# Idle products in eight of TensorE's waits instead of one, with changed orders of work

## The chip, the cores and the metric

The kernel runs on the 8 cores of one Trainium2 chip, each with its own share of the batch. The metric is the time in device microseconds of the slowest core, the median of several runs. TensorE is called PE here (its weight loads PEld), VectorE DVE, ScalarE ACT, GpSimd POOL and SyncE SP.

## The reference

A layer with two half feed-forward parts around differential attention, on x of 32 sequences of 256 tokens of width 128:

```python
x = x + 0.5 * ffn(layernorm(x))
x = x + attention(layernorm(x))
x = x + 0.5 * ffn(layernorm(x))

def ffn(x):            # 8 experts of width 256, the best 2 of each token count
    scores = sigmoid(x @ gate_w.T + balance_bias)
    best, idx = top_k(scores, 2);  comb[token, idx] = best / (sum(best) + 1e-6)
    h = silu(einsum("td,ehd->teh", x, w1))
    return einsum("te,ted->td", comb, einsum("teh,edh->ted", h, w2))

def attention(x):      # 16 heads of width 8, each with two pairs of q and k
    s1, s2 = causal(rope(q1) @ rope(k1).T / sqrt(8)), causal(rope(q2) @ rope(k2).T / sqrt(8))
    out = (softmax(s1) - lam * softmax(s2)) @ v
    return rms_norm(out) * head_norm_w * 0.8 @ Wo.T + bo
```

## The kernel before

Each core has 4 sequences, that is 1024 tokens. A half feed-forward part works on blocks of 512 tokens: blocks 0 and 1 are the first half, blocks 2 and 3 the last. Its steps on PE are FXT (turn the normalised x), FG (gate logits, 8 products of 16 columns), UP, one for each expert (6 products of 512 columns, since each float is split into a high and a low part and three of the four products are kept), and DN, one for each expert (16 records of 128x128). ACT makes the normalised x (`F normalise`, `ln_normalise`), the high parts of the weights (`split`) and silu; DVE makes the low parts (`split`, L835), the gate's choice and adds each expert's output (L786).

Attention goes by sequence, 0 to 3: XT (turn x), QK, V, then S, 12 tiles of scores for the maxima only, which DVE reduces (L912); NM, the turn of the maxima (L1082), which ACT, DVE (`max left`, L919) and POOL (`max low`) take apart into three bf16 parts that SP writes out and reads back as rows beside q; then T, 12 tiles of turned scores, with the maxima already taken off, of which ACT takes the exponential (L686); O, the weighing of v (L1038); NT, OT and OP, the turns of the output and its last product.

Each engine runs its steps in an order that is written out by hand: the table `PLANS` has one line of steps for each engine ("S 1 0" is tile 0 of step S of sequence 1). `plan` hands out the 8 PSUM banks round robin in the order of PE's line, and `freed` says which semaphore sets a bank free. Every step then waits on semaphores for its own data. `BUSY` is a second table: before a step that it names, PE makes so many idle products, each of the identity with itself into the bank of the step (two records in the trace). They stand after the wait for the bank and ahead of the step's wait for its data:

```python
free(step)
buf = banks(step.kind, step.i, step.u)
for _ in range(idle_products.get((step.kind, step.i, step.u), 0)):
    mm(buf[:, 0:P], ident[:], ident[:])
```

The first transfers are issued by SP in this order: x of block 0, gate_w, the four chunks of w1 (256 KB each, `split 0 1` to `split 0 4` wait for one each; `split 0 0` is gate_w's), the four of w2, x of block 1, and the attention's weights. The w1 chunks lie where later the tile `prob_sb` is, and have that name in the trace.

Of the kernel before, what the change touches and what calls it, by code (L numbers as in the profile page):

```python
# [77 lines left out]
FXT 0 0, FG 0 0, UP 0 0, UP 0 1, UP 0 2, UP 0 3, UP 0 4, DN 0 0, DN 0 1, DN 0 2, DN 0 3, DN 0 4, FXT 1 0, UP 0 5, UP 0  # L78
6, UP 0 7, FG 1 0, DN 0 5, DN 0 6, DN 0 7, UP 1 0, UP 1 1, UP 1 2, UP 1 3, XT 0 0, UP 1 4, QK 0 0, QK 0 1, V 0 0, XT 1
0, DN 1 0, DN 1 1, QK 1 0, QK 1 1, DN 1 2, V 1 0, DN 1 3, DN 1 4, S 0 0, S 0 1, S 0 2, S 0 3, S 0 4, UP 1 5, S 0 5, UP  # L80
1 6, S 0 6, S 0 7, S 0 8, S 0 9, S 0 10, S 0 11, S 1 0, UP 1 7, S 1 1, NM 0 0, DN 1 5, S 1 2, S 1 3, S 1 4, DN 1 6, DN
1 7, T 0 0, S 1 5, T 0 1, T 0 2, S 1 6, T 0 3, S 1 7, T 0 4, T 0 5, T 0 6, O 0 0, S 1 8, S 1 9, O 0 1, S 1 10, T 0 7,
S 1 11, T 0 8, XT 2 0, NM 1 0, T 0 9, T 0 10, QK 2 0, QK 2 1, T 0 11, O 0 2, O 0 3, V 2 0, XT 3 0, T 1 0, NT 0 0, T 1
1, QK 3 0, T 1 2, T 1 3, QK 3 1, T 1 4, T 1 5, O 1 0, T 1 6, T 1 7, O 1 1, S 2 0, T 1 8, S 2 1, T 1 9, S 2 2, S 2 3, T
1 10, T 1 11, S 2 4, S 2 5, S 2 6, S 2 7, S 2 8, O 1 2, S 2 9, O 1 3, S 2 10, S 2 11, OT 0 0, NT 1 0, OP 0 0, NM 2 0,
S 3 0, S 3 1, S 3 2, S 3 3, V 3 0, T 2 0, S 3 4, T 2 1, S 3 5, T 2 2, T 2 3, S 3 6, S 3 7, T 2 4, T 2 5, S 3 8, S 3 9,
O 2 0, S 3 10, S 3 11, OT 1 0, T 2 6, O 2 1, NM 3 0, T 2 7, T 2 8, T 2 9, T 2 10, OP 1 0, T 2 11, O 2 2, O 2 3, T 3 0,
# [8 lines left out]
0 2, DN 0 3, DN 0 4, FXT 1 0, set up 0 0, FG 1 0, lambda 0 0, DN 0 5, DN 0 6, DN 0 7, LN stats 0 0, F gate 1 0, LN
shift 0 0, LN stats 1 0, F gate 1 1, F gate 1 2, XT 0 0, F gate 1 3, LN shift 1 0, F gate 1 4, F gate 1 5, QK 0 0, QK
0 1, F gate 1 6, XT 1 0, DN 1 0, DN 1 1, V 0 0, QK 1 0, QK 1 1, V 1 0, DN 1 2, DN 1 3, DN 1 4, S 0 0, S 0 1, S 0 2, S
0 3, S 0 4, S 0 5, S 0 6, S 0 7, S 0 8, S 0 9, S 0 10, S 0 11, max left 0 0, S 1 0, S 1 1, S 1 2, DN 1 5, S 1 3, DN 1
6, S 1 4, DN 1 7, S 1 5, S 1 6, S 1 7, LN stats 2 0, LN shift 2 0, S 1 8, S 1 9, S 1 10, S 1 11, XT 2 0, max left 1 0,  # L100
LN stats 3 0, QK 2 0, QK 2 1, LN shift 3 0, V 2 0, XT 3 0, NT 0 0, QK 3 0, QK 3 1, ms 0 0, S 2 0, S 2 1, S 2 2, S 2 3,
S 2 4, S 2 5, S 2 6, S 2 7, S 2 8, S 2 9, S 2 10, S 2 11, OP 0 0, max left 2 0, NT 1 0, S 3 0, S 3 1, ms 1 0, S 3 2, S
3 3, V 3 0, S 3 4, S 3 5, S 3 6, S 3 7, S 3 8, S 3 9, S 3 10, S 3 11, max left 3 0, OP 1 0, F stats 2 0, F shift 2 0,
NT 2 0, FXT 2 0, ms 2 0, FG 2 0, F gate 2 0, F gate 2 1, F gate 2 2, F gate 2 3, F gate 2 4, F gate 2 5, F gate 2 6,
NT 3 0, OP 2 0, ms 3 0, DN 2 0, DN 2 1, DN 2 2, OP 3 0, F stats 3 0, F shift 3 0, DN 2 3, DN 2 4, FXT 3 0, DN 2 5, DN
# [5 lines left out]
0 3, UP 0 4, F normalise 1 0, FXT 1 0, set up 0 0, UP 0 5, UP 0 6, UP 0 7, F exp 1 0, lambda 0 0, UP 1 0, normalise 0
0, UP 1 1, XT 0 0, UP 1 2, UP 1 3, UP 1 4, normalise 1 0, XT 1 0, high 0 0, high 0 1, mid 0 0, mid 0 1, high 1 0, high
1 1, mid 1 0, mid 1 1, UP 1 5, UP 1 6, UP 1 7, NM 0 0, max mid 0 0, T 0 0, T 0 1, T 0 2, T 0 3, T 0 4, T 0 5, T 0 6, O
0 0, normalise 2 0, O 0 1, T 0 7, T 0 8, XT 2 0, NM 1 0, max mid 1 0, T 0 9, T 0 10, T 0 11, high 2 0, normalise 3 0,
# [1039 lines left out]
```

## Time and profile before

| | us |
|---|---|
| median of 3 runs (lowest, highest) | 237.03 (236.75, 237.75) |
| the profiled execution | 237.09 |
| its span, core 7, the slowest | 235.4 |
| PE busy, share of the span | 211.8, 90% |
| DVE | 159.6, 68% |
| ACT | 125.4, 53% |
| POOL | 83.2, 35% |

The profile shows one execution on its slowest core; a busy PE is not PE at its peak, since its time for one instruction depends on the clock that it was granted. The chain of work that ended last is made of PE for 62% of the span and of DVE for 20%.

### The profile page before, as it was taken

What the parts mean: (1) busy time and instruction counts of PE and PEld (TensorE: products, weight loads), DVE (VectorE), ACT (ScalarE), POOL (GpSimd) and SP (SyncE); (2) the same over time, 40 slices, a digit from 0 to 9 for tenths busy, and PEclk for the clock granted to TensorE, in tenths of its full rate; (3) what the DMA queues carried; (4) which work ended last, traced back from release to release, by engine and by line L of the source; (5) the groups of instructions that cost most, each with busy time, mean ns of one, the idle gap of its engine ahead of it and who ended that gap; (6) DMA issues with size and microseconds to landing.
All of it is one profiled execution on the core that took longest, in us unless ns stands there. A gap on an engine that the chain in (4) does not pass through costs nothing.

```text
span 235.4 us, 6107 instructions; the slowest of 8 cores (231.3 to 235.4 us)
## 1 busy us (share of the span) xinstructions
PE 211.8 (90%) x2380; PEld 177.6 (75%) x2380; DVE 159.6 (68%) x488; ACT 125.4 (53%) x176; POOL 83.2 (35%) x87
## 2 busy tenths in 40 slices
...
PEclk9859999999999799999999997999999999999999
...
DMA packets 13488, 12.23 MB, mean 52 GB/s; under 512 B 1814, under 2 KB 12136, under 8 KB 13416
## 3 DMA queue, kind: packets, MB, share of 16 engines
...
HBM read 4.30 MB, written 0.75 MB: 21 GB/s over the span
## 4 chain that ended last, share of the span: by engine, by line
PE 62%; DVE 20%; issue 6%; POOL 4%; DMA 3%; ACT 2%; SPq 0%; DVEq 0%; ACTq 0%; POOLq 0%
PE psum_ps L945 54%; DVE nmax_sb L912 16%; PE psum_ps L1038 5%; POOL rrms_sb L583 2%; DVE xs_sb L786 2%; PE psum_ps L949 2%; DMA xs_sb<-x 2%; DMA qs_sb<-max_rows 1%; ACT prob_sb L686 1%; ACT f_xn_sb L409 1%; DMA max_rows<-nmax_t_sb 1%; PE psum_ps L1082 1%; POOL f_rstd_sb L395 0%; DVE f_stats_sb L382 0%; ACT nmax_t_sb L708 0%
## 5 line engine op out<-in xcount | busy, mean ns | idle before, releaser
L945 PE MATMUL psum_ps<-w_sb,h_sb 128*128 128x128 f32 x512 | 59.5, 276 | 0.0
L945 PEld LDWEIGHTS psum_ps<-w_sb,h_sb 128*128 128x128 f32 x512 | 58.7, 193 | 0.5
L912 DVE TENSOR_REDUCE nmax_sb<-psum_ps 128x4 f32<-128x1024 f32 (+1 forms) x48 | 55.5, 1215 | 4.3 <-PE psum_ps L945 4.1
L686 ACT ACTIVATE prob_sb<-psum_ps 128x1024 f32<-128x1024 f32 x48 | 46.6, 1024 | 18.2 <-PE psum_ps L945 17.3
L678 ACT ACTIVATE h_sb<-psum_ps 128x1024 f32<-128x1024 f32 x32 | 32.3, 1025 | 32.7 <-PE psum_ps L945 32.5
L786 DVE SCALAR_TENSOR_TENSOR xs_sb<-psum_ps,comb_sb,xs_sb 128x128 f32<-128x128 f32 x128 | 35.9, 343 | 17.4 <-PE psum_ps L945 16.4
L945 PE MATMUL psum_ps<-f_xt_high_sb,w_high_sb 128*128 128x512 f32 x64 | 27.8, 434 | 1.3 <-DVE nmax_sb L912 1.3
L945 PE MATMUL psum_ps<-f_xt_high_sb,w_low_sb 128*128 128x512 f32 x64 | 26.4, 412 | 0.0
L945 PE MATMUL psum_ps<-f_xt_low_sb,w_high_sb 128*128 128x512 f32 x64 | 26.3, 410 | 0.0
L1038 PE MATMUL psum_ps<-prob_sb,v_sb 128*32 128x128 f32 (+1 forms) x512 | 23.9, 329 | 1.4 <-DVE nmax_sb L912 0.8
L945 PE MATMUL psum_ps<-qs_sb,kd_sb 64*128 64x256 bf16 (+1 forms) x256 | 19.1, 252 | 5.7 <-DMA qs_sb<-max_rows 3.2
L945 PE MATMUL psum_ps<-kd_sb,qs_sb 64*128 64x128 bf16 (+1 forms) x256 | 19.2, 252 | 5.3 <-DVE nmax_sb L912 2.9
L583 POOL TENSOR_TENSOR rrms_sb<-ms_eps_sb,minus_halves_sb 128x32 f32<-128x32 f32 x4 | 21.8, 5438 | 3.6 <-DVE ms_eps_sb L928 3.6
L1038 PEld LDWEIGHTS psum_ps<-prob_sb,v_sb 128*32 128x32 f32 x512 | 14.5, 109 | 9.5 <-issue 1.4
L945 PEld LDWEIGHTS psum_ps<-kd_sb,qs_sb 64*128 64x128 bf16 x256 | 9.2, 97 | 11.4 <-DVE nmax_sb L912 6.1
L945 PEld LDWEIGHTS psum_ps<-qs_sb,kd_sb 64*128 64x128 bf16 x256 | 9.1, 97 | 10.1 <-issue 4.8
L945 PEld LDWEIGHTS psum_ps<-f_xt_high_sb,w_high_sb 128*128 128x128 f32 x64 | 12.7, 198 | 4.8 <-DVE nmax_sb L912 1.9
L945 PE MATMUL psum_ps<-hide_sb,eye_sb 64*128 64x128 bf16 (+1 forms) x192 | 15.7, 241 | 0.0
L945 PE MATMUL psum_ps<-hide_t_sb,eye_sb 64*128 64x128 bf16 (+1 forms) x192 | 15.7, 241 | 0.0
L945 PEld LDWEIGHTS psum_ps<-f_xt_high_sb,w_low_sb 128*128 128x128 f32 x64 | 12.6, 197 | 3.2
L945 PEld LDWEIGHTS psum_ps<-f_xt_low_sb,w_high_sb 128*128 128x128 f32 x64 | 12.8, 199 | 2.5
L892 DVE SCALAR_TENSOR_TENSOR turned_sb<-psum_ps,bqk_sb,rope_sb 128x256 f32<-128x256 f32 x32 | 13.0, 477 | 1.7 <-PE psum_ps L945 1.7
...
## 6 DMA issues: line engine op xcount, KB each, us to landing
...
prob_sb<-w SPq DMA_DIRECT2D x4, 256.0 KB, 8.4
w_sb<-w SPq DMA_DIRECT2D x4, 256.0 KB, 8.3
xs_sb<-x SPq DMA_DIRECT2D x2, 256.0 KB, 6.0
...
rope_sb<-rope SPq DMA_DIRECT2D x1, 256.0 KB, 6.7
```

What stands on the lines that cost most here:

```text
L409: last = nc.scalar.activation(m.xn[:, t], x[:, t], ACT.Identity, bias=m.shift[:, t:t + 1], scale=m.rstd[:, t:t + 1])
L583: nc.gpsimd.tensor_tensor(rrms[:], ms_eps[:], minus_halves[:], ALU.pow).then_inc(rrms_ready, 1)
L678: nc.scalar.activation(h[:, m % NH].rearrange("p k t -> p (k t)"), got, ACT.Silu).then_inc(silu_ready, 1)
L686: nc.scalar.activation(prob[:, u % NP], got, ACT.Exp, scale=SCALE).then_inc(prob_ready, 1)
L786: last = nc.vector.scalar_tensor_tensor(out=x[:, t], in0=got[:, t * D:(t + 1) * D], scalar=comb[:, n % NCOMB, t, e:e + 1], in1=x[:, t], op ...
L892: last = nc.vector.scalar_tensor_tensor(out=turned[:, u, n, c * S:(c + 1) * S], in0=got[:, (2 * n + c) * S:(2 * n + c + 1) * S], scalar=bq ...
L912: nc.vector.tensor_reduce(nmax[:, b, :, h0:h0 + 512 // width], got.rearrange("p (s h k) -> p s h k", s=2, k=width), AX.X, ALU.max, negate= ...
L945: return nc.tensor.matmul(out, lhs, rhs, start=start, stop=stop)
L949: last = nc.tensor.transpose(buf[:, t * P:(t + 1) * P], source(t), ident[:])
L1038: last = nc.tensor.matmul(buf[2 * VC * i:2 * VC * (i + 1), b * P:S], v[:, k, b, pair, j:j + 2].rearrange("p a c -> p (a c)"), p, start=(j ...
L1082: last = nc.tensor.transpose(buf[0:HS, b * P:(b + 1) * P], nmax[:, b].rearrange("p s h -> p (s h)"), ident[:])
```

## The change

Only the strings `PLANS` and `BUSY` differ. `BUSY` names eight steps instead of one, with 50 products instead of 14, and the order of steps changes on PE, DVE, ACT and POOL; SP's line stays. Steps, their number and their shapes are the same, except for the idle products.

```diff
-BUSY = """FXT 0 0 14"""
+BUSY = """FXT 0 0 18, FG 0 0 5, S 0 0 2, NM 0 0 9, S 2 0 2, NM 2 0 3, S 3 0 5, T 2 0 6"""
...
     "ACT": """
-F normalise 0 0, split 0 0, split 0 1, FXT 0 0, split 0 2, split 0 3, split 0 4, F exp 0 0, UP 0 0, UP 0 1, UP 0 2, UP
...
+split 0 0, split 0 1, F normalise 0 0, FXT 0 0, split 0 2, split 0 3, F exp 0 0, UP 0 0, UP 0 1, UP 0 2, UP 0 3, split
...
     "POOL": """
-F rstd 0 0, F rstd 1 0, masks 0 0, set up 0 0, LN rstd 0 0, LN rstd 1 0, rotate 0 0, rotate 0 1, left 0 0, left 0 1,
...
+F rstd 0 0, masks 0 0, set up 0 0, F rstd 1 0, LN rstd 0 0, LN rstd 1 0, rotate 0 0, rotate 0 1, left 0 0, left 0 1,
```

On PE the moved steps are these: DN 0 0 to DN 0 2 stand ahead of UP 0 4; UP 1 5 to UP 1 7 stand among the S 0 tiles instead of around their end; DN 1 5 is ahead of S 0 11; NM 0 follows S 0 11 at once; V 1 is among the S 1 tiles; O 1 1 comes after S 2 0 and S 2 1; V 3 and NM 2 come ahead of OP 0 and NT 1; FXT 2 is ahead of T 3 0. On DVE the statistics of sequence 3 come ahead of XT 2, and LN stats 2 and LN shift 2 have the tile S 1 7 between them.

ScalarE in the first turn, as a piece of the difference (L409 is `F normalise`, L643 the splits, L670 the high part of the turned x, L673 the gate's exponential):

```order
 L634 UNCONDITIONAL_BRANCH
-L409 ACT_TABLE_LOAD
-L409 ACTIVATE f_xn_sb<-xs_sb,f_shift_sb,f_rstd_sb 128x128 x4
+L643 ACT_TABLE_LOAD
 L643 ACTIVATE gate_ws_sb<-gate_w_sb 128x8
 L643 ACTIVATE w_high_sb<-prob_sb 128x512
+L409 ACTIVATE f_xn_sb<-xs_sb,f_shift_sb,f_rstd_sb 128x128 x4
 L670 ACTIVATE f_xt_high_sb<-psum_ps 128x512
-L643 ACTIVATE w_high_sb<-prob_sb 128x512 x3
+L643 ACTIVATE w_high_sb<-prob_sb 128x512 x2
 L673 ACTIVATE ez_sb<-nz_sb 128x32
```

The normalise has moved behind the split of the first chunk of w1, which waits for that chunk's transfer.

TensorE around NM 0 (L1082), before. The products of `f_xt` and `w` are UP 1 7, those of `kd` with `qs` and of `hide` are tiles of scores and their masks, `w_sb<-h_sb` is a DN:

```order
L945 MATMUL psum_ps<-f_xt_high_sb,w_high_sb 128x512
L945 MATMUL psum_ps<-f_xt_low_sb,w_high_sb 128x512
L945 MATMUL psum_ps<-f_xt_high_sb,w_low_sb 128x512
L945 MATMUL psum_ps<-kd_sb,qs_sb 128x128 x8
L945 MATMUL psum_ps<-hide_sb,eye_sb 128x4x64 x4
L1082 MATMUL psum_ps<-ident_sb,nmax_sb 32x128 x2
L945 MATMUL psum_ps<-w_sb,h_sb 128x128 x8
```

The last three rows of UP 1 7 and the tile S 1 1 stand directly ahead of the turn of the maxima. The same place now:

```order
L945 MATMUL psum_ps<-w_sb,h_sb 128x128 x8
L945 MATMUL psum_ps<-kd_sb,qs_sb 128x256 x4
L945 MATMUL psum_ps<-hide_sb,eye_sb 128x2x64 x4
L945 MATMUL psum_ps<-ident_sb 128x128 x9
L1082 MATMUL psum_ps<-ident_sb,nmax_sb 32x128 x2
L945 MATMUL psum_ps<-kd_sb,qs_sb 128x128 x8
L945 MATMUL psum_ps<-hide_sb,eye_sb 128x4x64 x4
```

The turn now comes after the last tile of S 0 and nine idle products, and the tiles of S 1 after it.

VectorE from the last maxima of S 2 to the first of S 3, before (L919 is `max left 2`, L818 to L823 are NT 1, L931 is OP 0, L902 is V 3):

```order
L912 TENSOR_REDUCE nmax_sb<-psum_ps 128x2x2 x8
L931 TENSOR_TENSOR xs_sb<-psum_ps,o_sb 128x256
L919 TENSOR_TENSOR nmax_left_sb<-psum_ps,nmax_t_sb 32x256
L818 RECIPROCAL rsum_sb<-psum_ps 128x64
L820 TENSOR_TENSOR rsum_w_sb<-rsum_sb,stream_w_sb 128x64
L823 TENSOR_TENSOR o_w_sb<-psum_ps,rsum_w_sb 128x512
L912 TENSOR_REDUCE nmax_sb<-psum_ps 128x2x4 x2
```

And now:

```order
L912 TENSOR_REDUCE nmax_sb<-psum_ps 128x2x2 x8
L919 TENSOR_TENSOR nmax_left_sb<-psum_ps,nmax_t_sb 32x256
L818 RECIPROCAL rsum_sb<-psum_ps 128x64
L820 TENSOR_TENSOR rsum_w_sb<-rsum_sb,stream_w_sb 128x64
L823 TENSOR_TENSOR o_w_sb<-psum_ps,rsum_w_sb 128x512
L931 TENSOR_TENSOR xs_sb<-psum_ps,o_sb 128x256
L902 TENSOR_TENSOR v_sb<-psum_ps,bv_sb 128x8x2x8 x2
L912 TENSOR_REDUCE nmax_sb<-psum_ps 128x2x4 x3
```

OP 0 has moved behind NT 1, and V 3 from among the maxima of S 3 to ahead of them.

## Rows read from the trace of the kernel before

**Rows 1.** Spans: us from first to last instruction, mean granted TensorE clock.
```profile
core 0: 233.4 us, clock 0.971
...
core 7: 235.4 us, clock 0.971
```
**Rows 2.** Page, part 2: granted TensorE clock in 40 slices, in tenths.
```profile
PEclk9859999999999799999999997999999999999999
```
**Rows 3.** Windows, core 7: PE, PEld, DVE, ACT, POOL busy (instructions), clock, DMA, GB/s.
```profile
10.50:17.20 6.70, 6.15 (x19) 5.19 (x20) 4.86 (x25) 4.43 (x6) 0.00 (x0) 0.50 1.08 360
```
**Rows 4.** Timeline of PE, core 7, first turn: start, duration, instruction, [idle before <-releaser].
```profile
1.80 5.88 PE L945 MATMUL psum_ps<-ident_sb 128*128 128x128 f32 x28 [1.80 <-POOL ident_sb L538]
...
11.05 0.38 PE L945 MATMUL psum_ps<-gate_ws_sb,f_xt_high_sb 128*128 128x16 f32 x1 [1.41 <-DVE f_xt_low_sb L864]
...
12.78 0.77 PE L945 MATMUL psum_ps<-f_xt_high_sb,w_high_sb 128*128 128x512 f32 x1
...
17.19 0.44 PE L945 MATMUL psum_ps<-f_xt_low_sb,w_high_sb 128*128 128x512 f32 x1
...
21.91 9.09 PE L945 MATMUL psum_ps<-w_sb,h_sb 128*128 128x128 f32 x80
```
**Rows 5.** Core 7: issue of w1's first chunk, its microseconds to landing, the normalise.
```profile
1.83 0.43 SPq L431 DMA_DIRECT2D prob_sb<-w  x1
...
prob_sb<-w SPq DMA_DIRECT2D x1, 256.0 KB, 6.7
...
7.28 1.65 ACT L409 ACTIVATE f_xn_sb<-xs_sb,f_shift_sb,f_rstd_sb 128x128 f32<-128x128 f32 x4 [5.20 <-DVE f_shift_sb L401]
```
**Rows 6.** Timeline of ACT on core 0: the normalise, the first chunk's split.
```profile
6.63 1.65 ACT L409 ACTIVATE f_xn_sb<-xs_sb,f_shift_sb,f_rstd_sb 128x128 f32<-128x128 f32 x4 [4.54 <-DVE f_shift_sb L401]
...
8.72 0.63 ACT L643 ACTIVATE w_high_sb<-prob_sb 128x512 fp32r<-128x512 f32 x1 [0.35 <-DMA prob_sb<-w]
```
**Rows 7.** Timeline of DVE, core 7: max left 0, statistics of sequence 2, V 3.
```profile
82.52 0.41 DVE L919 TENSOR_TENSOR nmax_left_sb<-psum_ps,nmax_t_sb 32x256 f32<-32x256 f32 x1 [2.17 <-ACT nmax_t_sb L708]
...
95.08 0.48 DVE L382 BATCH_NORM_STATS2 a_stats_sb<-xs_sb 128x6 f32<-128x128 f32 x2
...
95.94 0.17 DVE L389 TENSOR_SCALAR a_var_eps_sb<-a_mean_var_sb 128x2 f32<-128x2 f32 x1
96.94 0.16 DVE L401 SCALAR_TENSOR_TENSOR a_shift_sb<-a_mean_var_sb,a_rstd_sb 128x2 f32<-128x2 f32 x1 [0.82 <-POOL a_rstd_sb L395]
...
143.14 0.48 DVE L902 TENSOR_TENSOR v_sb<-psum_ps,bv_sb 128x128 f32<-128x128 f32 x2
```
**Rows 8.** Timeline of DVE on core 1: max left 0.
```profile
81.62 0.41 DVE L919 TENSOR_TENSOR nmax_left_sb<-psum_ps,nmax_t_sb 32x256 f32<-32x256 f32 x1 [0.97 <-ACT nmax_t_sb L708]
```
**Rows 9.** Timeline of PE, core 7: O 1 1 and S 2 0.
```profile
119.56 1.51 PE L1038 MATMUL psum_ps<-prob_sb,v_sb 128*32 128x256 f32 x32
121.00 0.40 PE L945 MATMUL psum_ps<-kd_sb,qs_sb 64*128 64x128 bf16 x8
```
**Rows 10.** Core 7, S 2 and S 3: maxima on DVE; the window's busy times and clock.
```profile
121.66 13.67 DVE L912 TENSOR_REDUCE nmax_sb<-psum_ps 128x8 f32<-128x1024 f32 x12 [2.51 <-PE psum_ps L945]
...
152.32 2.36 DVE L912 TENSOR_REDUCE nmax_sb<-psum_ps 128x4 f32<-128x1024 f32 x2 [0.21 <-PE psum_ps L945]
...
138.07:154.68 16.61, 13.13 (x236) 10.37 (x236) 14.94 (x17) 7.61 (x9) 8.85 (x6) 0.90 0.03 8
```
**Rows 11.** Timeline of PE, core 7: T 3 0 and FXT 2.
```profile
163.05 0.40 PE L945 MATMUL psum_ps<-qs_sb,kd_sb 64*128 64x256 bf16 x4 [0.83 <-DMA qs_sb<-max_rows]
...
165.19 0.60 PE L949 MATMUL psum_ps<-ident_sb,f_xn_sb 128*128 128x128 f32 x4
```
**Rows 12.** DMA issues of core 2: the first chunk of w1, us to landing.
```profile
prob_sb<-w SPq DMA_DIRECT2D x1, 256.0 KB, 3.6
```
**Rows 13.** Timeline of DVE, core 7, near max low 1.
```profile
103.98 0.44 DVE L389 TENSOR_SCALAR a_var_eps_sb<-a_mean_var_sb 128x2 f32<-128x2 f32 x1
```
**Rows 14.** Timeline of POOL, core 7: max low 1.
```profile
103.73 0.66 POOL L624 TENSOR_TENSOR nmax_t_sb<-nmax_left_sb,nmax_t_sb 32x256 bf16<-32x256 f32 x1 [6.83 <-ACT nmax_t_sb L711]
```

More of the change, by code:

```diff
@@ L77 @@
     "PE": """
[L78 to L87, printed above, removed]
@@ L96 @@
[L96 to L105, printed above, removed]
@@ L107 @@
+1 0, S 3 3, S 3 4, S 3 5, S 3 6, S 3 7, S 3 8, S 3 9, S 3 10, S 3 11, OP 1 0, max left 3 0, F stats 2 0, F shift 2 0,
+FXT 2 0, NT 2 0, ms 2 0, FG 2 0, F gate 2 0, F gate 2 1, F gate 2 2, F gate 2 3, F gate 2 4, F gate 2 5, F gate 2 6,
+OP 2 0, NT 3 0, ms 3 0, DN 2 0, DN 2 1, DN 2 2, DN 2 3, DN 2 4, OP 3 0, F stats 3 0, F shift 3 0, DN 2 5, DN 2 6, FXT
+3 0, DN 2 7, FG 3 0, F gate 3 0, F gate 3 1, F gate 3 2, F gate 3 3, F gate 3 4, F gate 3 5, F gate 3 6, DN 3 0, DN 3
 1, DN 3 2, DN 3 3, DN 3 4, DN 3 5, DN 3 6, DN 3 7
@@ L109 @@
     "ACT": """
-F normalise 0 0, split 0 0, split 0 1, FXT 0 0, split 0 2, split 0 3, split 0 4, F exp 0 0, UP 0 0, UP 0 1, UP 0 2, UP
[L111 to L114, printed above, removed]
@@ new lines @@
+0, normalise 2 0, T 0 6, XT 2 0, O 0 1, NM 1 0, T 0 7, max mid 1 0, T 0 8, T 0 9, T 0 10, T 0 11, high 2 0, normalise
+3 0, high 2 1, O 0 2, O 0 3, XT 3 0, mid 2 0, T 1 0, T 1 1, mid 2 1, T 1 2, T 1 3, T 1 4, T 1 5, T 1 6, O 1 0, T 1 7,
+O 1 1, high 3 0, T 1 8, T 1 9, T 1 10, T 1 11, high 3 1, mid 3 0, mid 3 1, O 1 2, O 1 3, OT 0 0, NM 2 0, max mid 2 0,
+T 2 0, T 2 1, T 2 2, T 2 3, T 2 4, T 2 5, O 2 0, OT 1 0, T 2 6, T 2 7, NM 3 0, T 2 8, max mid 3 0, T 2 9, T 2 10, T 2
+11, F normalise 2 0, O 2 1, O 2 2, O 2 3, FXT 2 0, T 3 0, T 3 1, T 3 2, T 3 3, T 3 4, O 3 0, T 3 5, T 3 6, T 3 7, T 3
```

47 lines of the change are left out of this document (31 added, 16 removed).

## The prediction

> **What bounds the kernel now.** I read four views, in this order. The spans of the cores come first: the metric is the slowest core, 235.4 us on core 7, with core 0 at 233.4 [rows 1]. The median of the runs is 237.03, the profiled execution itself took 237.09, so 1.69 us lie around its span; I sum against 237.09 and see no difference to the median. The second view is the page's line of granted clocks [rows 2]: TensorE runs at its full level, 2.4 GHz, nearly everywhere, and below it in three places, near the start, at a third and at 60% of the span. In the first of them the clock stands at 0.50, 1.2 GHz, for 6.70 us [rows 3]. What an instruction loses there is in the rows of the first turn [rows 4]: the first expert products follow each other every 0.43 us until 17.19 (10 starts from 12.78 to 17.19) and every 0.236 us after it (20 from 17.19 to 21.91). The third view is PE's timeline before each fall: before the gate products it waited 1.41 us for VectorE's part of the turned x [rows 4], and before the other two falls for VectorE's maxima. The fourth is VectorE's timeline of the score stages: there the maxima (L912) run back to back, and PE waits for them. So PE bounds the start, the middle and the end; VectorE bounds S 0/S 1 and S 3.
>
> **The change, part by part.** Fifty idle products now stand in eight places, where 14 stood in one. A product is two records; 28 records took 5.88 us at the low level [rows 4], 0.21 each, and a record of the same shape and type at the high level takes 9.09/80 = 0.114. The 36 new products are thus 72 records, 8.2 us of PE time, all of it free only while PE waits anyway.
>
> *First turn.* The longer row of 18 ends near 1.80 + 36×0.21 = 9.4. The other edit is on ScalarE: the normalise that PE waits for now stands behind both splits, and so behind a transfer. On core 7 the first chunk of w1 was issued at 1.83 and took 6.7 us, to 8.53 [rows 5]; a split lasts 0.6, so the normalise starts at 9.16 where it started at 7.28: 1.88 later, and so do the turn and the gate's operands (11.05 to 12.93). For that, the products of expert 0, whose split used to come after, lose nothing. After the turn stand five products, 10 records. At the low level they take 2.1 us where the wait is 1.41: 0.7 too many. At the high level they take 1.14 and fit. How much the clock rises earlier decides the rest. Before, 10 expert products took 4.41 us at the low level, 2.05 more than at the high one, as if the row had begun at 12.78 + 2.05 = 14.83 at full speed. If the products hold the level up, the row begins after eight gate records at about 0.114, at 12.93 + 0.92 = 13.85, at full speed, a gain of 1.0; if the gate still runs low and the ten records overshoot, it stands 0.5 worse. I take 0 on core 7, between the two. Core 0 is hit harder, since its normalise started at 6.63 and its chunk was there only at 8.72 [rows 6], so that it goes to 9.35, 2.72 later. With the same two ends its row moves by +0.7 to +3.7; I take +2.0, which brings it to 235.4, level with core 7. So the slowest core gains nothing here: 0, with ends −2.9 (the chunk early on all cores) and +1.7 (core 0 at its bad end).
>
> *S 0 and S 1.* The turn of the maxima used to stand behind one score tile of S 1 and six expert products. It now follows the last maximum, after nine products. VectorE's wait of 2.17 for it goes [rows 7], and so does 0.82 before the shift of sequence 2, as a maximum is put between; one V of 0.48 comes in from S 3 [rows 7]. Sum −2.51 on VectorE. Nine products take 2.05 at the high level, and PE has room for them while VectorE ends its last maxima. Expert products that are moved ahead cost nothing as long as VectorE is behind. Core 1, whose clock didn't fall there, waited 0.97 only [rows 8], so 1.2 of the 2.17 is the clock's; if the level falls in spite of the products, the gain on VectorE is −1.3. Further on, S 2 moves ahead of the weighing of sequence 1 (1.51 long, 1.44 to the next start), but two more turned tiles (their score products at least 0.40 each, as the tile at 121.00) and two products (0.46) stand before it [rows 9]: −0.2. Against that, the statistics of sequence 3 now stand ahead of XT 2 on VectorE; those of sequence 2 run from 95.08 to 96.11 [rows 7], so up to 1.0, of which I take 0.6. I take **−2.1** (−2.7, with nothing lost at XT 2, to −0.9, with the level down).
>
> *S 3.* NT 1 is now behind NM 2, OP 0 and V 3 on PE, and OP 0 and V 3 ahead of the first maxima on VectorE. So S 3 starts later than before: V's 0.48 and, as I put it, 1.0 for PE's detour, with both together 1.5. But the stretch from 138.07 to the end of the last maximum, 152.32 + 2.36 = 154.68, is 16.61 us, and VectorE is busy for 14.94 of it; a maximum takes 13.67/12 = 1.14, so twelve of them alone are 13.7. The other 1.67 are waits for PE, whose clock stands at 0.90 on the mean there [rows 10]. V is out of the stretch and the waits should go: −2.1 there against +1.5 at its start. I take **−0.6** (−1.6 to +0.6). Three, five and six products (NM 2, S 3, T 2) take 0.7, 1.1 and 1.4; VectorE's and ScalarE's round trips of NM 2 cover them. If that cover is gone they cost that.
>
> *FXT 2* moves ahead of T 3 0, where PE waits 0.83 for the rows of maxima. Its four turns take 0.60 [rows 11]. **−0.5** (−0.8 to 0). From there on PE is nearly full to the end, and nothing covers or gives back.
>
> *The rest* (down products ahead of up products, mid and low parts, masks on GpSimd between its two rstd) moves work that is needed microseconds later: 0. SP's order isn't touched.
>
> Sum: 0 − 2.1 − 0.6 − 0.5 = −3.2, so 237.09 − 3.2 = **233.9 us**. The terms' ends, taken independent of each other, give 232.0 to 235.8 for this case.
>
> **The rivals.**
> *The first turn pays.* The chunk lands before 6.6 on the cores that matter, so the normalise doesn't move and the level rises early: −2.9 more, **231.0**. For it: landings differ between the cores, 3.6 us on core 2 [rows 12] against 6.7 on core 7; against: cores 0 and 7 both had theirs late.
> *No change.* Core 0's end of +1.7 becomes the slowest core's, S 0 keeps only its lower end, −0.9, the late start of S 3 eats its own gain, and FXT brings −0.5: 237.09 + 0.3 = **237.4**. For it: the delay on ScalarE is certain where the chunk is late.
> *Slower: idle products that aren't covered.* Every product stands in PE's order, and PE can't skip it if the data is already there. 72 records at 0.114 are 8.2 us; if two thirds of them, 5.5, delay work, and the gains are as above, the time is 237.09 − 3.2 + 5.5 = **239.4** (238.3 to 241.6). It passes the time before from 3.2 us uncovered on, and the bound of slower from 4.3. Against it: in each of the waits before, PE stood longer than the row put there, but for FG's.
> *VectorE and GpSimd get in each other's way.* The masks on GpSimd now run beside the first splits of VectorE. In the trace a VectorE step (L389) that lasts 0.17 at 95.94 [rows 7] took 0.44, from 103.98 to 104.42 [rows 13], while GpSimd's low part of the maxima ran from 103.73 to 104.39 [rows 14]. If two steps on the way to the gate wait up to 0.66 each, the first turn loses 1.3: **235.2**. The Trainium skill, page "SBUF — State Buffer", section "Who interferes with whom", states such a rule: VectorE and GpSimd share a pair of SBUF ports as an exclusive lock, so that a VectorE instruction with two SBUF inputs waits for a whole GpSimd instruction that reads SBUF, or the other way round. By that rule the splits, which read two SBUF tiles, would wait for the masks' selects, though not for memsets that only write; the stretched step above is in keeping with a wait until GpSimd's end.
>
> **How the numbers follow.** Forecast 0.55; the first turn pays 0.15; ports 0.05; no change 0.17; uncovered products 0.08. What a measurement can tell from no change is some 0.5%, 1.2 us: 235.85 to 238.2. Forecast, first turn and ports are below it: faster 0.75, same 0.17, slower 0.08. The predicted time is the forecast's. The range goes from 230.8, the first-turn case with a little below it, to 236.9, which holds the forecast's upper end, the ports and half of "no change"; left out are the slower case and the other half, 0.16.
>
> **What would show it.** In the changed profile: the normalise at L409 starting at 9.2 on core 7 and 9.4 on core 0; the granted clock at full level around 78 us and 143 us; no wait of VectorE before the first max left (L919), where 2.17 stood; the last maximum of S 3 some 2.5 us before 154.7; FXT 2's turns ahead of 162. Wrong would be: PE rows of idle products followed at once by work whose data had long been there; a level that falls as before; or a first expert row that begins at full speed before 12.

## The result and the profile after

The changed kernel takes 234.64 us (median of 6, 233.2 to 235.9) against 237.28 for the kernel before beside it; the ratio is 0.990 with a 95% interval of 0.988 to 0.992. The forecast was 233.9. A second set of runs gave 234.58 and 0.986 (0.981 to 0.991). Ratios and means of spans leave disturbed executions out.

The spans of the cores in the profiled execution (235.41 us) answer to [rows 1]; columns as there:

```profile
core 0: 229.1 us, clock 0.999
...
core 2: 233.4 us, clock 0.985
...
core 5: 233.0 us, clock 0.985
core 6: 231.3 us, clock 0.991
core 7: 232.9 us, clock 0.985
```

Before, all cores lay between 231.3 and 235.4. Now there are two kinds: three at 233 with a clock of 0.985, the others between 229 and 231. The time is that of the slowest, so it shows less than the mean core gained: over all executions 233.75 us before (20 executions, run with the first experiments) and 230.33 after (6), 3.4 us, of which 2.6 arrive. The profiled execution is a bad one of its kind: its mean span is 231.2. Of the other five, four have one core at 0.985, each time the slowest (232.4 to 234.2), and one has none.

The line of granted clocks on the page (of core 2, the slowest) answers to [rows 2], and below it the chain that ended last, by engine:

```profile
PEclk9959999999999999999999999999999999999999
...
PE 70%; DVE 11%; DMA 6%; issue 4%; POOL 4%; ACT 2%; SPq 1%; DVEq 0%; ACTq 0%; POOLq 0%
```

The falls at a third and at 60% of the span are gone; the one in the first turn is there still, on this core. DVE's share of the chain has gone from 20% to 11%, and the first chunk of w1 is in it now as a DMA.

*The late cores.* ACT and PE of core 7 in the first turn (start, duration, instruction, what it waited for), against [rows 4] and [rows 5]:

```profile
8.72 0.63 ACT L643 ACTIVATE w_high_sb<-prob_sb 128x512 fp32r<-128x512 f32 x1 [4.33 <-DMA prob_sb<-w]
9.26 1.63 ACT L409 ACTIVATE f_xn_sb<-xs_sb,f_shift_sb,f_rstd_sb 128x128 f32<-128x128 f32 x4
...
10.95 0.66 PE L949 MATMUL psum_ps<-ident_sb,f_xn_sb 128*128 128x128 f32 x4 [3.23 <-ACT f_xn_sb L409]
11.44 1.77 PE L945 MATMUL psum_ps<-ident_sb 128*128 128x128 f32 x10
13.01 0.38 PE L945 MATMUL psum_ps<-gate_ws_sb,f_xt_high_sb 128*128 128x16 f32 x1
...
14.74 0.77 PE L945 MATMUL psum_ps<-f_xt_high_sb,w_high_sb 128*128 128x512 f32 x1
...
19.04 0.39 PE L945 MATMUL psum_ps<-f_xt_low_sb,w_high_sb 128*128 128x512 f32 x1
```

The chunk lands near 8.7, so the normalise starts at 9.26 (7.28 before), and PE waits 3.23 us, since its 36 records ended at 7.7: the first 15 starts are 0.21 us apart and the last 20 are 0.11, so the level had risen under them, and the row was shorter than at the low level. Then the clock falls to 0.5 (1.2 GHz) from 12.1 to 18.9, and the first expert product starts at 14.74 instead of 12.78.

*The early cores.* Core 0, whose chunk was late before [rows 6], has it early now:

```profile
5.61 0.63 ACT L643 ACTIVATE w_high_sb<-prob_sb 128x512 fp32r<-128x512 f32 x1 [1.58 <-DMA prob_sb<-w]
6.57 1.65 ACT L409 ACTIVATE f_xn_sb<-xs_sb,f_shift_sb,f_rstd_sb 128x128 f32<-128x128 f32 x4 [0.33 <-DVE f_shift_sb L401]
...
11.25 0.48 PE L945 MATMUL psum_ps<-f_xt_high_sb,w_high_sb 128*128 128x512 f32 x1
```

No fall, and 11.25 at the high level instead of 11.80 at the low one. When the chunk lands belongs to the execution, not to the core. These cores have a wait that was not there before. DVE, POOL and PE of core 0:

```profile
12.22 3.81 DVE L748 TENSOR_SCALAR rest_sb<-ez_sb 128x32 f32<-128x32 f32 x1 [0.37 <-ACT ez_sb L673]
...
12.44 3.55 POOL L609 MEMSET qs_sb<- 128x2048 uint32 x2
...
23.80 0.47 PE L945 MATMUL psum_ps<-f_xt_high_sb,w_high_sb 128*128 128x512 f32 x1 [1.36 <-DVE w_low_sb L835]
```

VectorE's step at L748 takes 3.81 us (0.18 on core 7 before) and ends at 16.03, just after GpSimd's memset at 15.99. Behind it on VectorE stand the rest of the choice, the statistics of block 1 and the low part of chunk 2 (counted from 0: `split 0 3`, the weights of UP 0 4 and UP 0 5), for which PE waits 1.36 us. The memset is only a part of that: those statistics started at 18.20 and their x had landed at 17.37, so without the memset they could have started 0.8 us earlier.

*The score stages*, on VectorE of core 7, answer to [rows 7] and [rows 10]; the last row is the window's busy times, as there:

```profile
72.51 9.14 DVE L912 TENSOR_REDUCE nmax_sb<-psum_ps 128x4 f32<-128x1024 f32 x8 [0.39 <-PE psum_ps L945]
...
82.60 0.40 DVE L919 TENSOR_TENSOR nmax_left_sb<-psum_ps,nmax_t_sb 32x256 f32<-32x256 f32 x1
...
95.69 0.15 DVE L401 SCALAR_TENSOR_TENSOR a_shift_sb<-a_mean_var_sb,a_rstd_sb 128x2 f32<-128x2 f32 x1
...
138.48:152.67 14.19, 12.72 (x234) 9.54 (x234) 14.15 (x16) 7.77 (x10) 8.69 (x6) 1.00 0.02 6
```

The waits of 2.17 and 0.82 are gone, and S 3 is 14.15 of 14.19 us busy where it was 14.94 of 16.61. A wait has come in, too: within S 0 VectorE now waits 0.39 us for PE, which does UP 1 5 and UP 1 6 among the tiles of S 0; it is 0.39 to 0.42 on all eight cores, and before there was none. PE at NM 0, at FXT 2 and at T 3 0 (against [rows 11]):

```profile
79.60 2.27 PE L945 MATMUL psum_ps<-ident_sb 128*128 128x128 f32 x18
81.71 0.39 PE L1082 MATMUL psum_ps<-ident_sb,nmax_sb 128*32 128x128 f32 x2
...
159.75 0.63 PE L949 MATMUL psum_ps<-ident_sb,f_xn_sb 128*128 128x128 f32 x4
161.21 0.39 PE L945 MATMUL psum_ps<-qs_sb,kd_sb 64*128 64x256 bf16 x4 [0.83 <-DMA qs_sb<-max_rows]
```

FXT 2 stands ahead of T 3 0. The wait for the rows of maxima is 0.83 as before: FXT 2 didn't fill it.

The stages, worked out from starts and ends in the timelines of all cores (mean of the 8 in one profiled execution each, us). "Old first half, turn first" is the fastest kernel of the experiments:

| stage | before | changed | orders alone | products alone | old first half, turn first |
|---|---|---|---|---|---|
| start to first maximum of S 0 | 65.65 | 65.81 | 66.58 | 63.76 | 62.87 |
| to the last of S 0 | 13.69 | 14.14 | 13.94 | 13.69 | 14.15 |
| to the last of S 1 | 21.40 | 19.06 | 19.12 | 22.94 | 19.06 |
| to the first of S 2 | 19.91 | 19.99 | 19.85 | 20.48 | 19.99 |
| to the last of S 2 | 13.67 | 13.89 | 14.24 | 13.67 | 13.89 |
| to the first of S 3 | 2.74 | 3.99 | 4.07 | 2.67 | 3.99 |
| to the last of S 3 | 16.24 | 14.19 | 14.20 | 15.26 | 14.19 |
| to the first exponential of T 3 | 8.76 | 8.96 | 8.98 | 8.69 | 8.83 |
| to the last of T 3 | 12.81 | 12.46 | 12.47 | 12.81 | 12.47 |
| to the end | 58.96 | 58.70 | 58.72 | 58.95 | 58.72 |

The first line varies between executions: in a second profile of the changed kernel, with two late cores instead of three, it is 64.86, less than before. The other stages repeat there within about 0.1 us.

### The profile page after: what moved, and what is told of

Its sections match the earlier page's. It is cut to its first block, busy times and chain, and to the rows that moved or that the text cites. A ratio compares the mean times of both kernels' runs of the same rounds, so it can differ in the third digit from the quotient of the medians.

```text
span 233.4 us, 6239 instructions; the slowest of 8 cores (229.1 to 233.4 us)
## 1 busy us (share of the span) xinstructions
PE 215.4 (92%) x2452; PEld 182.6 (78%) x2452; DVE 159.8 (68%) x488; ACT 124.1 (53%) x176; POOL 83.2 (36%) x87
## 4 chain that ended last, share of the span: by engine, by line
PE 70%; DVE 11%; DMA 6%; issue 4%; POOL 4%; ACT 2%; SPq 1%; DVEq 0%; ACTq 0%; POOLq 0%
PE psum_ps L945 61%; DVE nmax_sb L912 9%; PE psum_ps L1038 6%; DMA prob_sb<-w 3%; PE psum_ps L949 2%; POOL rrms_sb L583 2%; DMA kd_sb<-parts_sb 2%; DMA qs_sb<-max_rows 1%; DVE xs_sb L786 1%; DMA max_rows<-nmax_t_sb 1%; SPq L488 1%; ACT f_xn_sb L409 1%; ACT prob_sb L686 1%; ACT h_sb L678 0%; PE psum_ps L1082 0%
## 5 line engine op out<-in xcount | busy, mean ns | idle before, releaser
L945 PE MATMUL psum_ps<-w_sb,h_sb 128*128 128x128 f32 x512 | 60.2, 275 | 0.5 <-DVE nmax_sb L912 0.5
L945 PE MATMUL psum_ps<-f_xt_high_sb,w_low_sb 128*128 128x512 f32 x64 | 25.8, 403 | 0.0
L945 PE MATMUL psum_ps<-kd_sb,qs_sb 64*128 64x128 bf16 (+1 forms) x256 | 18.4, 245 | 4.3 <-DVE nmax_sb L912 2.3
L945 PE MATMUL psum_ps<-qs_sb,kd_sb 64*128 64x256 bf16 (+1 forms) x256 | 18.0, 244 | 2.3 <-DVE nmax_sb L912 1.6
L395 POOL TENSOR_TENSOR a_rstd_sb<-a_var_eps_sb,a_minus_half_sb 128x2 f32<-128x2 f32 x4 | 2.8, 701 | 44.1 <-DVE a_var_eps_sb L389 44.1
L945 PE MATMUL psum_ps<-ident_sb 128*128 128x128 f32 x100 | 15.1, 310 | 1.8 <-POOL ident_sb L538 1.8
L945 PEld LDWEIGHTS psum_ps<-kd_sb,qs_sb 64*128 64x128 bf16 x256 | 8.4, 94 | 9.7 <-issue 3.6
L945 PEld LDWEIGHTS psum_ps<-ident_sb 128*128 128x128 f32 x100 | 13.9, 220 | 2.2 <-POOL ident_sb L538 1.8
L945 PEld LDWEIGHTS psum_ps<-f_xt_high_sb,w_high_sb 128*128 128x128 f32 x64 | 12.6, 197 | 3.1 <-issue 0.6
L945 PE MATMUL psum_ps<-hide_sb,eye_sb 64*128 64x128 bf16 (+1 forms) x192 | 15.0, 234 | 0.0
L945 PE MATMUL psum_ps<-hide_t_sb,eye_sb 64*128 64x128 bf16 (+1 forms) x192 | 15.0, 234 | 0.0
```

Of the source, the lines that this page charges most:

```text
L395: nc.gpsimd.tensor_tensor(m.rstd[:], m.var_eps[:], m.minus_half[:], ALU.pow).then_inc(m.rstd_ready, 1)
L945: return nc.tensor.matmul(out, lhs, rhs, start=start, stop=stop)
```

## The experiments

All times against the kernel before on the same chip; the experiments ran on three chips, on which the kernel before has mean spans of 233.75, 233.81 and 233.53. The mean span is over the cores and the executions that count (how many in brackets), the clock likewise.

| kernel | ratio to before (95%) | mean span | clock |
|---|---|---|---|
| before | 1 | 233.75 (20) | 0.973 |
| changed | 0.990 (0.988 to 0.992) | 230.33 (6) | 0.997 |
| changed, again | 0.986 (0.981 to 0.991) | 230.23 (5) | 0.997 |
| orders alone | 0.996 (0.994 to 0.999) | 232.51 (9) | 0.980 |
| products alone | 0.992 (0.990 to 0.993) | 232.92 (5) | 0.996 |
| turn first | 0.987 (0.983 to 0.990) | 230.60 (6) | 0.997 |
| set up later | 0.993 (0.990 to 0.997) | 231.12 (7) | 0.997 |
| turn products only | 0.996 (0.994 to 0.998) | 232.69 (8) | 0.987 |
| turn first, split early | 0.984 (0.980 to 0.988) | 230.00 (6) | 0.999 |
| old first half | 0.974 (0.972 to 0.976) | 228.47 (5) | 0.999 |
| old first half, turn first | 0.973 (0.971 to 0.975) | 228.32 (5) | 0.999 |
| the same, turn products only | 0.987 (0.984 to 0.990) | 230.65 (6) | 0.990 |
| the same, 14 products | 0.993 (0.990 to 0.996) | 231.46 (12) | 0.983 |
| the same, turn products and NM 0 | 0.983 (0.978 to 0.988) | 229.51 (5) | 0.993 |

**Orders alone.**

```diff
-BUSY = """FXT 0 0 18, FG 0 0 5, S 0 0 2, NM 0 0 9, S 2 0 2, NM 2 0 3, S 3 0 5, T 2 0 6"""
+BUSY = """FXT 0 0 14"""
```

> The changed kernel with its new orders, but with the old 14 idle products ahead of FXT 0 and no others. Theory, that the clock is what the products buy: the granted clock falls again to 0.5 near 78 us and near 140 us on most cores. VectorE's wait before max left 0 is then above 1 us instead of about 0.6, and S 3 waits for PE by about 1.5 us more; with the first turn low for longer, the time is 236.0 to 237.5, close to the kernel before. Rival, that the orders carry the gain and the products are decoration: 234.3 to 235.0, the changed kernel's time.

The time was as the theory said (0.996 of 237.72 is 236.8), but mostly not for its reason. In the profile the level fell after the first turn on one core only, and the table shows the gains of S 1 and S 3 in full (19.12 and 14.20). PE of core 2 waits at NM 0 for as long as nine products would last:

```profile
81.36 0.38 PE L1082 MATMUL psum_ps<-ident_sb,nmax_sb 128*32 128x128 f32 x2 [2.13 <-DVE nmax_sb L912]
```

What moved the two stages in this execution is the order. Over all executions the clock is 0.980 against 0.997, but that doesn't show what the products of the score stages do: in the profile the level was low in the first turn on all eight cores, for 3.4 to 10.2 us, against three in the changed kernel's, and that is nearly all that the clock lost there.

**Products alone.** The kernel before, with the changed kernel's `BUSY`.

```diff
-BUSY = """FXT 0 0 14"""
+BUSY = """FXT 0 0 18, FG 0 0 5, S 0 0 2, NM 0 0 9, S 2 0 2, NM 2 0 3, S 3 0 5, T 2 0 6"""
```

> The kernel before in all its orders, with the changed kernel's eight rows of idle products. Theory, that products help only where PE would wait anyway: nine products ahead of NM 0 stand here behind a tile of S 1, an expert and another tile, when the maxima have long been taken, so that they delay max left 0 by up to 2.0 us and give back up to 1.2 by the clock; the first turn, with the normalise early as it was, gains 1 to 2 us on the late cores, and S 3 gains 1 by the clock. Together 236 to 237.5, so about half of the 2.6 us at best. Rival, that the products alone are the change: 234.3 to 235.

As expected: the first turn gains 1.9 us in the mean, S 3 1.0, and S 1 loses 1.5, since nine products stand in front of a turn whose data is there. The time, 235.89, is just below the theory's range. VectorE of core 4, where the level held, waits 2.99 for it; on the one core of the kernel before whose level held it was 0.97 [rows 8]:

```profile
80.59 0.41 DVE L919 TENSOR_TENSOR nmax_left_sb<-psum_ps,nmax_t_sb 32x256 f32<-32x256 f32 x1 [2.99 <-ACT nmax_t_sb L708]
```

The difference of 2.02 is the length of nine products (18 records at 0.114 are 2.05). On the four other cores the level fell near 75 us all the same, and S 1 took up to 23.71.

Orders and products alone bring 1.2 and 0.8 us of mean span, together 3.4; the loss in S 1 is of the size of what the sum lacks. At NM 0 the products cost nothing where the new order leaves PE waiting.

**Turn first.**

```diff
     "ACT": """
-split 0 0, split 0 1, F normalise 0 0, FXT 0 0, split 0 2,
+split 0 0, F normalise 0 0, FXT 0 0, split 0 1, split 0 2,
...
     "DVE": """
-masks 0 0, F stats 0 0, split 0 0, F shift 0 0, split 0 1, FXT 0 0,
+masks 0 0, F stats 0 0, split 0 0, F shift 0 0, FXT 0 0, split 0 1,
```

> The changed kernel, but in the first turn ScalarE does the normalise and the high part of the turned x ahead of the first w1 chunk's split, and VectorE the low part of the turned x ahead of its split. Theory, that the slow cores of the changed kernel (2, 5 and 7 in the profile: 232.9 to 233.4 us against 229.1 to 231.3) are those whose first chunk lands near 8.7 us and that lose the clock while PE waits 3.3 us for the normalise: on every core the normalise starts near 6.5 to 7.7, the gate's products near 10.3 to 11.3, no core is at the low level after 7 us for more than one stretch, all spans are 229 to 231.5, and the time is 231.3 to 233. Rival, that those cores are late for another reason, or that the splits behind the turn now hold up the first expert products: 234 to 235.5.

The late cores are gone from the profile, as the theory said: the first expert products start between 11.4 and 12.6 us on all cores, and the slowest core is at 232.2. But the time, 234.12, is in the rival's range: the ratio moved little, from 0.990 and 0.986 to 0.987, and the mean span is 0.3 us worse. Every core has the other wait now, and the step at L748 is 4.20 us long on core 0. PE there:

```profile
25.28 0.47 PE L945 MATMUL psum_ps<-f_xt_high_sb,w_high_sb 128*128 128x512 f32 x1 [1.78 <-DVE w_low_sb L835]
```

**Set up later.**

```diff
     "POOL": """
-F rstd 0 0, masks 0 0, set up 0 0, F rstd 1 0,
+F rstd 0 0, F rstd 1 0, masks 0 0, set up 0 0,
```

> The changed kernel with GpSimd's old order: the masks and the set up after both rstd, as before. Theory, that VectorE's step at L748, 3.81 us long on core 0 where it took 0.18 in the kernel before, is held by the memset at L609 that ends at the same moment (15.99 and 16.03): it takes under 0.3 us on all cores, PE's wait of 1.3 to 1.9 us for w_low ahead of UP 0 4 on cores 0, 4 and 6 goes, and those cores' spans shrink by 1.0 to 1.9 us. The late cores 2, 5 and 7, where that step took 0.6, gain 0.5 at most, so the time, that of the slowest core, falls by 0 to 0.5: 234.1 to 234.8. Rival, that the long record is a quirk of the trace and PE waits for the choice of the experts for its own length: spans as in the changed kernel.

The step at L748 is 0.18 us long on all cores: GpSimd's work beside it had held it. But PE's wait ahead of UP 0 4 is still there on four cores. DVE, POOL and PE of core 0:

```profile
12.81 0.18 DVE L748 TENSOR_SCALAR rest_sb<-ez_sb 128x32 f32<-128x32 f32 x1 [0.78 <-ACT ez_sb L673]
...
18.68 0.87 DVE L382 BATCH_NORM_STATS2 f_stats_sb<-xs_sb 128x6 f32<-128x128 f32 x4 [3.44 <-DMA xs_sb<-x]
...
22.03 1.91 DVE L739 CAST top_atf_sb<-top_at_sb 128x4 f32<-128x4 uint32 x1
...
22.55 1.37 POOL L547 MEMSET v_sb<- 128x1536 f32 x1
...
26.35 0.67 PE L945 MATMUL psum_ps<-f_xt_high_sb,w_high_sb 128*128 128x512 f32 x1 [3.73 <-DVE w_low_sb L835]
```

The statistics of block 1 wait for their x, which landed at 18.7 here, and the low part of chunk 2 stands behind them. And the hold by GpSimd has moved rather than gone: another of its memsets (L547, to 23.92) now runs beside the second half of the choice, and a CAST of 128x4 that takes 0.17 us in the changed kernel takes 1.91 on all eight cores, to just after that memset's end. From the start of the statistics to that of the low part it is 6.85 us on core 0, where it was 4.77 in the changed kernel. So the late x and GpSimd's memsets both hold up that low part, and moving one memset away let the x and another memset show. The time, 236.74, is above the range expected, and the mean span 0.8 us above the changed kernel's; whether the moved hold is all of that isn't shown. (The profiled spans, 230.7 in the mean, are shorter only beside the changed kernel's profile with three late cores; in its second profile they are 230.1.)

**Turn first, split early.**

```diff
     "DVE": """
-FG 0 0, F gate 0 0, F gate 0 1, F gate 0 2, F stats 1 0, ... F gate 0 6, split 0 3, split 0 4,
+FG 0 0, split 0 3, F gate 0 0, F gate 0 1, F gate 0 2, F stats 1 0, ... F gate 0 6, split 0 4,
```

> The first-turn kernel (normalise and turned x ahead of the first chunk's split) with one more step moved: VectorE makes the low part of chunk 2 right after the gate's logits, ahead of the choice and of the statistics of block 1, which wait for x of block 1. Theory, that all cores of the first-turn kernel waited 1.2 to 2.4 us ahead of UP 0 4 because this low part stood behind those: the wait is under 0.3 us, the time from the first expert product to S 0 falls from 53.1 to 51.3 to 51.9 us, the spans are 228 to 230, the time 231.5 to 233. Rival, that the next late thing, the normalise of block 1 or the choice of experts, takes its place: 53 us as before, time 233.5 to 235.

On core 0 the wait ahead of UP 0 4 is gone, and the next late thing, the normalise of block 1, takes much of its place:

```profile
25.56 0.63 PE L949 MATMUL psum_ps<-ident_sb,f_xn_sb 128*128 128x128 f32 x4 [1.19 <-ACT f_xn_sb L409]
```

From the first expert product to S 0 it is 52.8 us in the mean, 0.3 less than in "turn first" and not the 1.2 to 1.8 expected; the rival was right on the stage. The time, 232.8, is in the theory's range, but the mean span is only 0.6 us below that of "turn first". This stage explains half of it, and in the profiles the other half lies ahead of the first expert product (11.74 instead of 12.04).

**Old first half, and the same with the turn first.** The orders of the kernel before up to UP 1 0 on PE, DVE, ACT and POOL, all else as changed; the second also has the turned x ahead of the first chunk's parts.

```diff
     "ACT": """
-split 0 0, split 0 1, F normalise 0 0, FXT 0 0, split 0 2, split 0 3, F exp 0 0, ...
+F normalise 0 0, split 0 0, split 0 1, FXT 0 0, split 0 2, split 0 3, split 0 4, F exp 0 0, ...
...
-F normalise 0 0, split 0 0, split 0 1, FXT 0 0,
+F normalise 0 0, split 0 0, FXT 0 0, split 0 1,
```

> The changed kernel, but with the kernel before's order of the first block up to UP 1 0 on all four engines; all 50 products stay. Theory: the reorder of the first block costs, by the late chunk and the late low part, and the first products are what gains there. With the old order and the products, the time to the first maximum of S 0 was 63.8 us in the mean of the cores (53.4 + 12.3 in the kernel before, 52.7 + 13.1 in the changed one); the rest of the changed kernel takes 165.4. So spans of 229.2 in the mean, slowest core 230.5, time 231.8 to 233. Rival, that the new order of the first block is needed for what follows: time 234 to 236.

> The same with the high and low parts of the turned x ahead of those of the first w1 chunk. It takes away what is left of the wait for a late chunk: cores with the chunk at 8.7 us gain up to 0.5 us, the others lose up to 0.4, because the first expert product waits for a split that comes later. Time within 0.6 us of the kernel with the old order of the first block: 231.5 to 233. Rival, that a late chunk is what makes the slowest core there too: 0.8 us or more faster than it.

Both came out faster than expected: 231.29 and 230.94 us, ratios of 0.974 and 0.973. The new order of the first block was a loss, of 1.9 us in the mean span and more in the slowest core, since with the old order the eight cores lie close together. In the second kernel's profile they lie between these two:

```profile
core 0: 229.0 us, clock 0.999
...
core 6: 227.8 us, clock 0.998
```

This version beats both kernels, the one before by 6 us and the changed one by more than 3.

**Fewer products**, on the changed kernel and on this one:

```diff
-BUSY = """FXT 0 0 18, FG 0 0 5, S 0 0 2, NM 0 0 9, S 2 0 2, NM 2 0 3, S 3 0 5, T 2 0 6"""
+BUSY = """FXT 0 0 18, FG 0 0 5"""
```

> The changed kernel with idle products ahead of FXT 0 (18) and FG 0 (5) alone; the other six places, 27 products, have none. With the orders alone the stages from the last maximum of S 0 on took as long as in the changed kernel (S 0's end to S 1's end 19.0 us against 19.0, S 3 14.20 against 14.19), so the theory is now that the later products bring next to nothing: the stages stay within 0.5 us of the changed kernel's, the granted clock falls near 80 or 140 us on one core in eight at most, and the time is 234.2 to 235.2. Rival, that they hold the level up there in most runs: it falls on several cores at 78 to 84 or 140 to 147 us, and the time is 235.5 to 236.5.

> The fastest kernel so far (old order of the first block, turned x ahead of the first chunk's parts, 50 products; 230.9 us, spans 228.3 in the mean) with the idle products ahead of FXT 0 and FG 0 alone. In the changed kernel the same cut gave 236.3, but there one write of the maxima's rows also took 2.9 to 3.2 us where it takes 1.7 otherwise. Theory, that the 27 later products keep the level up near 80, 140 and 160 us on about one core in two: spans in the mean 229.2 to 230, slowest core 231 to 232, time 232.5 to 234. Rival, that the slow write made that run and the later products bring nothing: 230.7 to 231.4.

My revised theory, that the later 27 products bring next to nothing, fell: 0.996 against 0.990 on the changed kernel, as the rival said, and 2.3 us of mean span on the faster one (230.65 against 228.32, more than the theory there had). More than half of that is the clock. It fell near 80 us on four of eight cores, and near 140 or 160 on four. Core 1 (window, busy times of PE, PEld, DVE, ACT and POOL, clock):

```profile
77.78:84.61 6.83, 6.83 (x49) 5.89 (x44) 4.94 (x6) 1.66 (x2) 0.66 (x1) 0.50 0.05 14
```

Where the level is down for 6.8 us, as here, S 1 ends 21.68 us after S 0, for 3.4 us (core 0) 20.15, and where it holds 19.00: the long fall takes 2.7 us, more than the stage had gained (21.40 to 19.06). Another part, about 1 us, is a slow transfer. From the last maximum to T 3 it took 9.8 us in the mean of the five cores whose level held there, instead of 8.83, since the fourth write of the rows of maxima took up to twice as long. DMA of core 0 in its first half, 152.5 to 154.3 us, and in its second, 154.3 to 156.1 (queue: packets, MB, share; issues with us to landing):

```profile
q1 hardware_dynamic: 45, 0.05, 9.8%
q8 instruction: 1, 0.02, 5.5%
q14 instruction: 1, 0.01, 1.1%
...
max_rows<-nmax_t_sb SPq DMA_DIRECT2D x1, 48.0 KB, 3.4
...
q1 hardware_dynamic: 3, 0.00, 1.3%
```

And the same write with all 50 products, 152.3 to 154.1 us:

```profile
q1 hardware_dynamic: 48, 0.05, 10.2%
q14 instruction: 1, 0.01, 1.3%
...
max_rows<-nmax_t_sb SPq DMA_DIRECT2D x1, 48.0 KB, 1.6
```

In the slow case a packet of 0.02 MB on the queue q8, which the page calls "instruction", runs in the middle of the write, and three of the write's 48 packets come after the others. In the three kernels with the slow write, those with 23 and 32 products, such a packet starts 0.2 to 0.7 us into it on all eight cores, and it takes 2.39 to 3.35 us; in the eleven other profiles none starts in its first 1.3 us on any core, and it takes 1.55 to 1.93. That the three packets wait behind the code is inferred from this; no run moved the code alone.

```diff
-BUSY = """FXT 0 0 18, FG 0 0 5, S 0 0 2, NM 0 0 9, S 2 0 2, NM 2 0 3, S 3 0 5, T 2 0 6"""
+BUSY = """FXT 0 0 14"""
```

> The same kernel with the 14 products ahead of FXT 0 of the kernel before and no others. Against the run beside it, it tells what the 9 added products of the first turn bring. Theory: the level falls near 10 us on most cores, as in the kernel before (8 of 8 were low there for 3.4 to 6.9 us), worth 1 to 2 us of the first expert products: time 234 to 235.5. Rival, that the gain of the first turn is not the clock but the order: within 0.5 us of the run beside it.

The ratio is 0.993, and all eight cores are low in the first turn, for 3.4 or 6.8 us (in the kernel before it was seven of them). From the start to S 0 it takes 65.20 us, 2.3 more than with the nine added products: nine products of the first turn bring about as much as the 27 later ones. (This kernel has no slow write, so the mean spans of the two, 231.46 and 230.65, differ by less.)

```diff
-BUSY = """FXT 0 0 18, FG 0 0 5, S 0 0 2, NM 0 0 9, S 2 0 2, NM 2 0 3, S 3 0 5, T 2 0 6"""
+BUSY = """FXT 0 0 18, FG 0 0 5, NM 0 0 9"""
```

> The same kernel with products ahead of FXT 0, FG 0 and NM 0 (18, 5 and 9) alone. Theory, that of the later six places NM 0 matters most, since PE waits there longest for VectorE: no core falls near 80 us, one in three at most near 140 or 160, time 231 to 232.5, so at least half of the later products' gain. Rival, that NM 0 brings nothing without the others: the time of the kernel with the first turn's products alone, 232.5 to 234.

By the stages it is as the theory said: no core falls near 80, S 1 ends 18.97 us after S 0 on all of them, and three of eight fall near 140. The time, 232.97, is above the theory's range and in the rival's. At 229.51 the mean span is half-way between 230.65 and 228.32, and it has the slow write too.

**The changed kernel again.**

> The changed kernel itself once more, on the same chip as its neighbours: 234 to 235.5 us, ratio 0.985 to 0.993. In the one or two executions whose trace is at hand, the slowest cores are those whose first w1 chunk lands after 8 us and whose first expert product comes after 14 us. Rival: the slowest cores have an early chunk, and are slow by a wait ahead of UP 0 4 or later.

The two slowest cores of its profile are 4 and 2, with 232.8 and 231.3 us; in both the first chunk's split starts at 8.86 and the first expert product near 15 us. The rival is out for these executions. ACT on core 4:

```profile
8.86 0.63 ACT L643 ACTIVATE w_high_sb<-prob_sb 128x512 fp32r<-128x512 f32 x1 [4.04 <-DMA prob_sb<-w]
9.40 1.63 ACT L409 ACTIVATE f_xn_sb<-xs_sb,f_shift_sb,f_rstd_sb 128x128 f32<-128x128 f32 x4
```

## Why the prediction was right, and where it was not

The time, 234.64 against 233.9, lies in the range, and the sign is right. That it came so near is in part luck: the gains of the later stages came out near the sum, while the first turn, taken as nothing for the slowest core, made the first expert product of the three slowest cores 1.5 to 2.0 us later than before, and how many cores it makes late changes from execution to execution. By its steps, with the means of the eight cores in the two profiles:

- **S 0 and S 1: −2.1 forecast, −1.8 measured.** S 1 and the way to S 2 gained 2.3 (21.40 + 19.91 to 19.06 + 19.99). On core 7 the stretch to S 1's end lost 2.52, where 2.51 was summed (the V of 0.48 in that sum is V 1, which comes from ahead of S 0 and not from S 3). But S 0 itself lost 0.45 (13.69 to 14.14): expert products moved ahead were to cost nothing as long as VectorE is behind, and VectorE waits 0.39 for them. The share given to the clock was right for the kernel before, where S 1 took 20.28 on the one core whose level held and about 21.5 on the others. What was wrong is the step that without the products the level falls there: with the orders alone it held on seven of eight cores in the profiled execution. The lower end, −0.9 with the level down, holds for a fall of 3.4 us (S 1 at 20.01 and 20.15), but was too good for one of 6.8: then S 1 takes 21.68, and nothing is gained.
- **S 3: −0.6 forecast, −0.8 measured** (18.98 to 18.18). It starts 1.25 later (1.5 forecast), and the stretch is 2.05 shorter (2.1 forecast). S 2 ahead of it is 0.2 longer (13.67 to 13.89), which I had not counted; the two products there are not the cause, since with the orders alone it takes 14.24.
- **FXT 2: −0.5 forecast, −0.4 measured** over the three last stages, but not in the way forecast. It was to fill PE's wait for the rows of maxima, and that wait is 0.83 as before; the stretch up to T 3 is 0.2 longer, and the gain is that FXT 2 no longer stands among the tiles of T 3 (12.81 to 12.46), with 0.26 from there to the end.
- **First turn: 0 forecast, +0.2 measured up to S 0 in the mean, +2.0 on core 7's first expert product**, and here two steps failed. The one on the late chunk was right for core 7 (normalise at 9.26, forecast 9.16; gate at 13.01, forecast 12.93). But the first expert product came 1.96 later and ran low until 18.9, outside the ends that I gave, both of which had the expert products at full speed. The row of 18 ended at 7.7 and not at 9.4, as the level rose under it (in the kernel before the last records of the row were 0.11 apart already), and left PE idle for 3.2 us, after which the level fell. It was wrong for core 0, whose chunk came at 5.6, as a landing belongs to the execution. The rival "the first turn pays" came true on some cores, where a sign that I had named for being wrong showed, a first expert row at full speed before 12 (11.25 on core 0); the slowest cores are those where it did not.
- **"The rest: 0"** was the step that failed outright. The low part of chunk 2, moved behind the choice and the statistics of block 1 with their late x, and GpSimd's memset, moved beside the choice, made a wait of 1.3 to 1.9 us on four of the cores with an early chunk (after it the level even fell on core 6, from 25.7 to 29.2 us). With the old order of the first block it is gone, and with the products kept the mean span is 1.9 us shorter than the changed kernel's.
- **The rival of VectorE and GpSimd** was priced by two steps of 0.66 on the splits. The splits kept 0.69, and it was GpSimd that waited there: on core 7 a select (L551) that began beside one took 0.82 us, and the same 0.28 later. What was held on VectorE was a step with one input, L748, by two memsets in a row of 3.5 us together, for up to 4.3 us at once. The Trainium skill, page "SBUF — State Buffer", section "Who interferes with whom", lists `tensor_scalar` among the operations that can enter a mode in which VectorE takes both port pairs and so contends with GpSimd; this trace agrees (L748, 3.81 us beside the memset, 0.18 with the memset moved).
- **The rival of uncovered products** is what the products alone show: in the old order, nine products cost S 1 1.5 us in the mean, 2.0 where the level held. In the new order they are covered (S 1 takes 19.06 with them and 19.12 without).
- **The sum's ends.** Taken as independent (the root of the sum of their squares), the terms' ends give 230.8 to 236.3 and not the 232.0 to 235.8 of the prediction; the time lies in both.
